# Both clamps of the sigmoids' exponentials on DVE instead of Pool, with new stage orders of the four lanes

## The diff under test

The two clamps are DVE instructions now, with the same operands; ScalarE's logarithms wait for DVE's counter instead of Pool's. DVE's list of stages gets `gdvM` at its head and `gateM` ahead of `silu`. Pool's list loses `gdvM`, and of `gateM` keeps the mask row, which waits for its load alone. All four strings of `ORDER` are others: Pool's has 288 entries instead of 320, DVE's 672 instead of 608, those of TensorE and ScalarE the same number as before.

```diff
 ORDER = {
     "pool": (
...
     ),
...
 }
...
@@ -552,8 +551,8 @@
             ["rms1", "gdv", "rms2", *s_pe, "sWo", "rms3", "gate", "up", "down", "ln1v", *x_pe, "xWo", "ln2v"],
             ["rms1l", "rms1", "gE", "dE", "vE", "gdvL", "gdvS", "rms2l", "rms2", *s_act, "sAT", "rms3l", "rms3",
              "gateE", "gateL", "gateS", "ln1sq", "ln1l", "ln1r", *x_act, "xAT", "ln2sq", "ln2l", "ln2r"],
-            ["scan", *s_dve, "x2", "silu", "hidden", "ln1", *x_dve, "xsum", "top"],
-            ["sq1", "xn1", "gdvM", "th", "a", "xs", "x1", "sq2", "xn2", "sq3", "xr", "xn3", "gateM", "mask", "ln2"])
+            ["gdvM", "scan", *s_dve, "x2", "gateM", "silu", "hidden", "ln1", *x_dve, "xsum", "top"],
+            ["sq1", "xn1", "th", "a", "xs", "x1", "sq2", "xn2", "sq3", "xr", "xn3", "mask", "ln2"])
         ph.ctx_loaded = [sem(f"context_loaded{s}") for s in range(FRONT_LANES)]
         qh = Part(sem, "q", LANES, ["h"], ["xr", "up", "xq"], ["top"], ["none"])
         LEVELS = 6
@@ -593,8 +592,8 @@
         STAGES = {
             "pe": ["rms1", "gdv", "rms2", "skv", "sq", *SELF, "sWo", "rms3", "gate", "up", "down", "ln1v", "xkv", "xq", *CROSS, "xWo", "ln2v"],
             "act": ["rms1", "gdv", "gdvL", "rms2", "sq", "skv", *SELF, "rms3", "gate", "gateL", "ln1", "ln1v", "xq", "xkv", *CROSS, "ln2", "ln2v"],
-            "dve": ["gdvS", "skv", *SELF, "sWo", "silu", "up", "ln1v", "xkv", *CROSS, "xWo", "ln2v"],
-            "pool": ["load", "rms1", "gdvM", "gdvS", "xs", "rms2", "sWo", "rms3", "gateM", "ln2v"],
+            "dve": ["gdvM", "gdvS", "skv", *SELF, "sWo", "gateM", "silu", "up", "ln1v", "xkv", *CROSS, "xWo", "ln2v"],
+            "pool": ["load", "rms1", "gdvS", "xs", "rms2", "sWo", "rms3", "mask", "ln2v"],
         }
         for engine, without in (("pe", ("S1", "S3", "norm")), ("act", ("S0", "S1", "S2", "S3", "OT", "norm")), ("dve", ("P0", "P1", "P2", "P3", "PV", "OT", "AT"))):
             STAGES[engine] = [stage for stage in STAGES[engine] if not (stage[0] in "sx" and stage[1:] in without)]
@@ -676,10 +675,6 @@
 
                         pool.wait_ge(act_did[s], AC.upto(it, "rms1"))
                         then(pool.tensor_tensor(n.xn[:, :], n.x0[:, :], n.rstd[:, :], ALU.mult), "xn1")
-                    elif stage == "gdvM":
-
-                        pool.wait_ge(act_did[s], AC.upto(it, "vE"))
-                        then(pool.tensor_scalar(n.e[:, 0:3 * P], n.e[:, 0:3 * P], HIGH, None, ALU.min), "gdvM")
                     elif stage == "gdvS":
 
                         pool.wait_ge(act_did[s], AC.upto(it, "gdvS"))
@@ -706,10 +701,8 @@
 
                         pool.wait_ge(act_did[s], AC.upto(it, "rms3"))
                         then(pool.tensor_tensor(n.xn[:, :], n.x2[:, :], n.rstd[:, :], ALU.mult), "xn3")
-                    elif stage == "gateM":
-
-                        pool.wait_ge(act_did[s], AC.upto(it, "gateE"))
-                        then(pool.tensor_scalar(n.e[:, :], n.e[:, :], HIGH, None, ALU.min), "gateM")
+                    elif stage == "mask":
+
                         pool.wait_ge(ph.ctx_loaded[s], 32 * (it + 1))
                         then(pool.tensor_scalar(n.maskrow[:, :], n.mask_u8[:, :], 1.0, -BIG, ALU.subtract, ALU.mult), "mask")
 
@@ -807,13 +800,13 @@
                             act.activation(n.e[:, j * P:(j + 1) * P], b[1][:, (j + 1) * P:(j + 2) * P], ACT.Exp, scale=scale, bias=nb_gdv[:, j:j + 1])\
                                 .then_inc(act_did[s], AC.step(s, name))
                     elif stage == "gdvL":
-                        act.wait_ge(pool_did[s], PO.upto(it, "gdvM"))
+                        act.wait_ge(dve_did[s], DV.upto(it, "gdvM"))
                         front_sigmoid(act, it, s, "gdv", slice(0, 3 * P))
                     elif stage == "gate":
                         act.wait_ge(pe_did[s], PE.upto(it, "gate"))
                         act.activation(n.e[:, :], b[1][:, :], ACT.Exp, scale=-1.0).then_inc(act_did[s], AC.step(s, "gateE"))
                     elif stage == "gateL":
-                        act.wait_ge(pool_did[s], PO.upto(it, "gateM"))
+                        act.wait_ge(dve_did[s], DV.upto(it, "gateM"))
                         front_sigmoid(act, it, s, "gate", slice(0, 4 * P))
                     elif stage == "ln1":
                         act.wait_ge(pe_did[s], PE.upto(it, "down"))
@@ -853,7 +846,13 @@
                         dve.wait_ge(front_loaded, 16 * len(FRONT_WEIGHTS))
                         for w, j in ((w_qkv, 1), (w_gate, 2), (w_up, 2)):
                             dve.tensor_scalar(w[:, :, :], w[:, :, :], w_rms[:, j:j + 1], None, ALU.mult).then_inc(w_folded, 1)
-                    if stage == "gdvS":
+                    if stage == "gdvM":
+                        dve.wait_ge(act_did[s], AC.upto(it, "vE"))
+                        then(dve.tensor_scalar(n.e[:, 0:3 * P], n.e[:, 0:3 * P], HIGH, None, ALU.min), "gdvM")
+                    elif stage == "gateM":
+                        dve.wait_ge(act_did[s], AC.upto(it, "gateE"))
+                        then(dve.tensor_scalar(n.e[:, :], n.e[:, :], HIGH, None, ALU.min), "gateM")
+                    elif stage == "gdvS":
                         dve.wait_ge(pool_did[s], PO.upto(it, "xs"))
                         then(dve.tensor_tensor_scan(n.h[:, 3 * P:4 * P], n.h[:, P:2 * P], n.h[:, 2 * P:3 * P], 0.0, ALU.mult, ALU.add), "scan")
                     elif stage == "sWo":
```

More of the change, by code:

```diff
@@ L120 @@
     "pool": (
[L121 to L124, removed]
+        "0011100101223322323300011122233300011100101122233322323300011122233300011100101122233322323300011122"
+        "2333000111001011222333223233000111222333000111001011222333223233000111222333000111001011222333223233"
@@ L125 @@
+        "0001112223330001110010112223332232330001112223330001110010112223332232330001112223330123"
     ),
     "pe": (
[L127 to L135, removed]
@@ L136 @@
-        "0310220123312321230233200213031231032102310131000210130102210331213013021210230101301210123323202032"
-        "03123131200213101321230321023032031222331232232332233233"
+        "0101001001102102301130100201102230130312101312021031201213010321013323200212303123120301233101212303"
+        "2102302303221021330132212320330210320321310321023011301002011022301303121013120210312012130103210133"
+        "2320021230312312030123310121230321023023032210213301322123203302103203213103210230113010020110223013"
@@ new lines @@
+        "0312101312021031201213010321013323200212303123120301233101212303210230230322102133013221232033021032"
+        "0321310321023011301002011022301303121013120210312012130103210133232002123031231203012331012123032102"
+        "3023032210213301322123203302103203213103210230113010020110223013031210131202103120121301032101332320"
+        "0212303123120301233101212303210230230322102133013221232033021032032131032102301130100201102230130312"
+        "1013120210312012130103210133232002123031231203012331012123032102302303221021330132212320330210320321"
@@ L138 @@
+        "3103210230113010020110223013031210131202103120121301032101332320021230312312030123310121230321023023"
+        "0322102133013221232033021032032131032102301130100201102230130312101312021031201213010321013323200212"
+        "30312312030123310121230321023023032212331322232332323233"
     ),
     "act": (
-        "0010110001110202311230300211031223103010212103301100211233230203112320021313120233022133000212103312"
-        "0212310323001232131023023112303002110312231030102121033011002112332302031123200213131202330221330002"
@@ L142 @@
[L142 to L146, removed]
@@ L147 @@
-        "2112332302031123200213131202330221330002121033120212310323001232131023023112303002110312231030102121"
-        "0330110021123323020311232002131312023302213300212133222332323233"
+        "0101010001112002321130300210131223301001221100131300212133230201312231200313012233022033012201133010"
+        "2212130332001232311203023211303002101312233010012211001313002121332302013122312003130122330220330122"
+        "0113301022121303320012323112030232113030021013122330100122110013130021213323020131223120031301223302"
@@ new lines @@
+        "2033012201133010221213033200123231120302321130300210131223301001221100131300212133230201312231200313"
+        "0122330220330122011330102212130332001232311203023211303002101312233010012211001313002121332302013122"
+        "3120031301223302203301220113301022121303320012323112030232113030021013122330100122110013130021213323"
+        "0201312231200313012233022033012201133010221213033200123231120302321130300210131223301001221100131300"
+        "2121332302013122312003130122330220330122011330102212130332001232311203023211303002101312233010012211"
@@ L149 @@
+        "0013130021213323020131223120031301223302203301221332212333223233"
     ),
     "dve": (
[L151 to L154, removed]
@@ L155 @@
-        "1320031120201133002123130011223312023302213322030132102303102131002113002132132003112020113300212313"
```

(9 more changed lines are left out.)

## The computation

```python
def min_gru(x, Wg, bg, Wv, bv, Wd, bd):
    g = linear(x, Wg, bg)
    v = linear(x, Wv, bv)
    d = linear(x, Wd, bd)
    x_scan = jax.nn.sigmoid(g) * jnp.tanh(v)
    a = 0.001 + 0.998 * jax.nn.sigmoid(d)
    ...                                   # scan: h[t] = a[t] * h[t-1] + x_scan[t]

def glu_ffn(x, Wgate, Wup, Wout):
    return linear(jax.nn.silu(linear(x, Wgate)) * linear(x, Wup), Wout)

x = x + min_gru(rmsnorm(x, w_rms_mix), Wg, bg, Wv, bv, Wd, bd)
x = x + sliding_attn(rmsnorm(x, w_rms_attn), Wqkv, Wo)
x = x + glu_ffn(rmsnorm(x, w_rms_ffn), Wgate, Wup, Wout)
...
x = _layernorm(x + _L0_attn_ref(...)); x = _layernorm(x + _L0_xattn_ref(...)); ...
```

## Where the time went without the edit

| | before |
|---|---|
| median of 3 runs | 1059.03 us |
| the profiled execution | 1061.24 us |
| its span, slowest core (7) | 1059.5 us |
| the other cores | 1048.3 to 1053.9 us |
| PE busy, whole span | 944.4 us (89%) |
| DVE busy | 665.6 us (63%) |
| ACT busy | 596.9 us (56%) |
| POOL busy | 291.7 us (28%) |

### One profiled run, no edit

One profiled execution on the slowest core, in us unless ns is written; L12 is line 12 of the kernel. 1 busy time (PEld: TensorE's weight loads), 2 busy tenths in 40 slices (PEclk: granted clock), 3 DMA queues, 4 the chain that ended last, 5 costly groups with the idle time before them and its releaser, 6 DMA issues. The chain is left out here.

```text
span 1059.5 us, 24965 instructions; the slowest of 8 cores (1048.3 to 1059.5 us)
## 1 busy us (share of the span) xinstructions
PE 944.4 (89%) x10514; PEld 662.7 (63%) x10514; DVE 665.6 (63%) x1289; ACT 596.9 (56%) x1461; POOL 291.7 (28%) x518
## 2 busy tenths in 40 slices
PE   4999899989999998989998999899669899999987
PEld 3667567567666766766675776676326666566663
DVE  1676877768667775766767577686655444455433
ACT  3556755765775575576567557655725634446332
POOL 4323532352352244234235323521000110020100
PEclk9999999999999999999999999999769999799998
DMA  5500000000000000000000000000000000000000
GB/s 129 158 11 9 2 3 11 9 4 11 9 1 6 13 4 4 12 9 3 11 9 2 3 12 9 2 1 2 6 0 2 4 5 5 4 5 2 2 3 6
DMA packets 21584, 13.30 MB, mean 13 GB/s; under 512 B 9440, under 2 KB 19744, under 8 KB 21472
## 3 DMA queue, kind: packets, MB, share of 16 engines
q1 hardware_dynamic: 21472, 11.70, 4.5%
HBM read 11.43 MB, written 0.26 MB: 11 GB/s over the span
## 5 line engine op out<-in xcount | busy, mean ns | idle before, releaser
L442 DVE TENSOR_REDUCE m_front<-banks 128x4 f32<-128x512 f32 x256 | 174.6, 682 | 47.5 <-PE banks L377 29.9
L444 DVE TENSOR_TENSOR zels_front<-banks,m_front 128x512 f32<-128x512 f32 x256 | 177.0, 691 | 8.8
L422 ACT ACTIVATE PT_front<-banks 128x512 f32<-128x512 f32 x256 | 148.4, 594 | 59.4 <-PE banks L387 58.4
L387 PE MATMUL banks<-ident,zels_front 128*128 128x128 f32 x1024 | 152.1, 279 | 4.2 <-DVE zels_front L444 3.7
L370 PE MATMUL banks<-Kbd_front,qT_front 32*128 32x512 f32 x512 | 147.0, 640 | 0.6 <-ACT PT_front L422 0.4
L387 PEld LDWEIGHTS banks<-ident,zels_front 128*128 128x128 f32 x1024 | 118.2, 142 | 33.6 <-DVE zels_front L444 14.9
L1187 POOL TENSOR_TENSOR PT<-zels,unit 128x512 f32<-128x512 f32 x20 | 25.5, 1277 | 231.9 <-ACT zels L1561 195.5
L607 ACT ACTIVATE rstd_front<-banks,eps 128x128 f32<-128x128 f32 x160 | 58.7, 367 | 46.9 <-PE banks L777 30.2
L395 PE MATMUL banks<-PT_front,V_front 128*32 128x128 f32 x2048 | 69.8, 276 | 14.2 <-ACT PT_front L422 14.1
L395 PEld LDWEIGHTS banks<-PT_front,V_front 128*32 128x32 f32 x2048 | 51.4, 109 | 28.0 <-ACT PT_front L422 22.8
L333 PE MATMUL banks<-w_q,ident_bf 128*128 128x512 bf16 x202 | 62.6, 411 | 4.6 <-issue 2.3
(11 more groups left out here) (315 smaller groups left out, 1929.3 us busy)
## 6 DMA issues: line engine op xcount, KB each, us to landing
x_front<-in_xT_dram SPq DMA_DIRECT2D x32, 64.0 KB, 2.6
ctxT_front<-in_ctxT_dram SPq DMA_DIRECT2D x32, 48.0 KB, 1.9
mask_u_front<-in_key_mask_dram SPq DMA_DIRECT2D x32, 16.0 KB, 3.2
x_all<-in_w_r_dram SPq DMA_DIRECT2D x2, 256.0 KB, 6.3
w_q<-in_w_q_dram SPq DMA_DIRECT2D x1, 512.0 KB, 4.5
w_k<-in_w_k_dram SPq DMA_DIRECT2D x1, 512.0 KB, 5.6
w_v<-in_w_v_dram SPq DMA_DIRECT2D x1, 512.0 KB, 5.8
w_o_t<-in_w_o_t_dram SPq DMA_DIRECT2D x1, 512.0 KB, 6.7
```

What stands on the lines that cost most here:

```text
L387: last = xp(out[:, j * P:(j + 1) * P], n.zels[:, u, j * P:(j + 1) * P], ident[:, :])
L422: act.activation(n.PT[:, u, :], n.bank[u % 2][:, :], ACT.Exp, scale=-1.0).then_inc(ph.act[s], ph.AC.step(s, f"{t}PT{u}"))
L442: dve.tensor_reduce(top, scores, AX_X, ALU.min).then_inc(ph.dve[s], ph.DV.step(s, f"{t}max{u}"))
L444: dve.tensor_tensor(n.zels[:, u, :].rearrange("p (h k) -> p h k", h=HU), scores, top.unsqueeze(2).broadcast_to([P, HU, P]), ALU.subtract). ...
```

## Measured

Change in run time: -4.8%.

The median of all four executions was 1010.17 us after 1058.43 before; the ratio is 0.9519 (95% interval 0.9476 to 0.9561). The profiled execution took 1007.51 us.

A forecast was written before the change was run, and what follows sets the result against it. TensorE was taken to set the pace, with 60 us of idle time to win. About 13 us from two waits, plus 4 us from new orders, less 4 us of new DVE waits, gave 1046 us, range 1024 to 1065.

The forecast's parts named there:

- the bound: Front: the change takes no work from TensorE, so only its idle time can be won, 60 us in eight rounds.
- the direction: Whole kernel: faster by over 0.5%, chance 0.66; within 0.5% 0.17; slower by over 0.5% 0.17.
- the price of the clamps on DVE: DVE in the front: wide clamp 432 ns, narrow one about 0.33 us, with 4 us of new waits set against the gain.
- the whole saving of a clamp reaches ScalarE at once: Each lane's gate chain about 1.06 us shorter, recurrence chain about 0.84; ScalarE waits for both clamps, so gains at once.
- which waits the clamps made: TensorE's waits before second norm (10.9 us) and down projection (5.5 us): most go, about 13 us; probabilities, third norm unlinked.
- the strings, taken as worth 4 us: The new orders re-deal the other 20 us of TensorE's waits, of which 4 us were taken as won.
- The way to the slower side that I named: DVE's fixed order: a waiting clamp delays scores; TensorE losing 1.5 us net a round gives about 1071 us; slower 0.17.

## Afterwards

### Why the prediction's direction was right and its size wrong

The main cause of the 4.8% is the two parts of the change together: the clamps (the min on a sigmoid's exponential) on DVE instead of Pool, and the new strings (the fixed order in which each engine serves the four lanes). With the clamps moved to DVE and the old strings kept, the kernel took 1043.4 us, or 1037.2 with the clamps earlier in DVE's string; with the new strings and the clamps left on Pool it took 1064.4 us, 0.5% slower than before; with both it took 1008.2 (the median of all four executions is 1010.2). All of the gain lies in the front, the part in which each core takes all 32 sequences. Of the front's 49.8 us the move alone is worth 19.2 to 23.7 (its end fell from 750.6 to 731.4 or 726.9 us), and the strings, once the clamps are short, the other 26.1 to 30.6 (to 700.8).

- Right in the main: the bound. I took TensorE's idle time, put at 60 us in the front, for all that could be won. It was 77.2 us over the whole front and fell to 37.8, and TensorE's waits fell from 50.4 to 12.3 us between 60 and 690 us. But some 10 of the 49.8 us came from TensorE's busy time (673.2 to 663.0 us), which I had taken for fixed. The time after the front hardly moved (299.6 and 300.6 us).
- Right: the direction, and nearly the price of the clamps on DVE under the new strings. They were put at 0.43 and 0.33 us and at 4 us of new waits; they take 0.48 and 0.35 us, and the front ends 5.7 us later with them than with no clamp at all. Under the old strings they cost 12.9 to 17.4 us.
- Wrong in its reading: that the whole saving of a clamp reaches ScalarE at once. In the kernel before ScalarE stood idle for the 32 narrow clamps for only 8.0 us in all, 0.25 us each, and the narrow clamp got 0.8 us shorter.
- Wrong: which waits the clamps made. I gave them the waits of the lane's own chain, the square ahead of the second norm and the product ahead of the down projection, 13 us, and said of the probabilities (12.3 us) and the third norm (8.0 us) that no clamp stands close ahead of them. With the clamps on DVE and the old strings it was the other way round: the third norm's wait went, the probabilities' fell to 6.2 us, while the square kept 7.8 of its 10.9 us and the down projection waited 10.1 us, not less. With no clamp anywhere in the old strings both kinds fell: the square to 5.2 us and the down projection from 4.8 to 0.2 (10.3 us together), the probabilities to 8.0 us and the third norm to nothing (12.3 us together). So the lane's own chain counted, and what I had left out counted at least as much. The clamp stood ahead of the probabilities and the third norm in the queues of Pool and ScalarE, which other lanes use too: Pool took a third norm 1.78 us after its input was there, behind a clamp of 1.49 us and a mask row; ScalarE took an exponential only after a logarithm of another lane that waited for its clamp. I had followed the chain of one lane and not the queues.
- Wrong by far: the strings, taken as worth 4 us. With no clamps in either, the new ones end the front 18.9 us before the old ones (695.1 against 714.0 us); and they lose 5.7 us to clamps on DVE where the old ones lose 12.9 to 17.4. This term, 4 us in my sum, is the one that was off the most: the strings brought 26.1 to 30.6 us of front on top of the clamps. I sized the re-dealt waits one by one from the trace, and took two large ones (12.3 and 8.0 us) for nearly fixed; they shrank together, to at most 2.8 us each in the kernel after. That each wait in a fixed interleave depends on the places of the others is my reading of this, which no run isolates.
- The way to the slower side that I named, a clamp holding back the scores, is real: in the old strings with the clamps placed early TensorE waited 10.7 us for the scores' subtraction, against 3.0 in the kernel before. But it cost less than Pool's clamps had, and the new DVE string avoids it: that wait is 0.2 us there.

What stays open: which of the four new strings carries the 18.9 us was not tried, as they are laid out for each other; and the places of the clamps in the old strings, and on Pool in the new ones, followed a rule, so a search might place them better than 1037.2 and 1064.4 us.

### What to carry to other kernels

An instruction on an engine that takes its work in order is to be costed by all that stands behind it there, in this engine's queue and in the queue of the engine that waits for it, not by the chain of its own data alone: here a wait of 8.0 us with no clamp in its chain went to nothing when the clamps left its engine's queue. And re-deal a fixed interleave after a duration changes, and judge the new one only together with that change: the same strings ended the front 8.9 us later with clamps of 1.17 and 1.49 us on Pool, and 26 to 31 us earlier with the clamps on DVE, where they take 0.35 and 0.42 to 0.48 us.

### What the hardware showed that was not expected

Eight of the 32 wide clamps on DVE took 648 to 654 ns, the other 24 about 427. Each of the eight overlaps two elementwise instructions of Pool, and the second of those is longer too; none of the 24 overlaps any. The timeline of the kernel after, at one of them:

```profile
307.22 0.40 POOL L698 TENSOR_TENSOR sq_front<-x_front 128x128 f32<-128x128 f32 x1 [1.22 <-DVE x_front L860]
...
307.25 0.65 DVE L854 TENSOR_SCALAR zels_front<-zels_front 128x512 f32<-128x512 f32 x1
...
307.58 0.64 POOL L699 TENSOR_TENSOR x_front<-x_front 128x128 f32<-128x128 f32 x1
...
307.94 0.72 ACT L614 ACTIVATE zels_front<-zels_front,one 128x512 f32<-128x512 f32 x1 [0.72 <-DVE zels_front L854]
```

Pool's square runs first (0.40 us, as before), the clamp starts 0.03 us behind it and takes 0.65, and Pool's sum, which took 454 ns in the kernel before, takes 0.64 and ends 0.3 us after the clamp. The two look as if they took turns. Under "Who interferes with whom" of "SBUF — State Buffer" the Trainium skill says that DVE in a two-port mode and GpSimd share a pair of ports as an exclusive lock; the trace agrees in that both got longer, the clamp by 0.22 us and Pool's sum by 0.18 us. It does not show a lock on all of what the profile records of an instruction: the clamp overlaps the square by 0.37 us and Pool's sum overlaps the clamp by 0.32 us, 0.15 and 0.14 us more than each got longer. Nor does it show the mode that the clamp runs in. With the clamps on DVE and the old strings there is a second case: eight wide clamps overlap the end of a Pool product by 0.18 us and the start of a Pool mask row by 0.20, and take 0.47 us instead of 0.42. In the kernel after it is about 8 x 0.22 = 1.8 us of DVE in the whole front, so no part of the outcome hangs on it.
